# Cross attention: the output projection as three products of 16-bit halves, its left operand split on GpSimd

## The edit

The projection's two 32-bit products (one for each half of the 256 columns) become six 16-bit ones: high by high, high by low, low by high. The weights are scaled by 64 and split once, at the start; tanh of the gate is divided by 64 for it. The attention block `c_an` is split for each batch by GpSimd (`split_attention`), behind the mask, the context and the router's weights. Rooting and scaling of x1 (`normalize_pair`) move behind that. In the last body the projection of the batch before comes one step later.

```diff
+            def split_attention(b):
+                pool.wait_ge(s_an, b.n + 1)
+                pass_wait(pool, s_pass_pool)
+                pool.tensor_copy(anh[:, :], an[:, :]).then_inc(s_anh, 1)
+                pool.wait_ge(s_anh, b.n + 1)
+                pool.tensor_tensor(anl[:, :], an[:, :], anh[:, :], ALU.subtract).then_inc(s_anl, 1)
...
                 bias_x(b)
-                if has_three_before(b) and b.par:
-                    normalize_pair(b.before().before().before())
                 if later(b, 1):
                     widen_mask(later(b, 1))
                 if later(b, 3):
                     split(later(b, 3))
...
                     split_router(b.n - NB + TAIL - 2)
+                if not is_first(b):
+                    split_attention(b.before())
+                if has_three_before(b) and b.par:
+                    normalize_pair(b.before().before().before())
 
             pool.sem_inc(s_kept, 2)
             pool.memset(k.roots.one_half[:, :], 1.5).then_inc(s_pass_pool, 1)
             widen_mask(fixed(0))
+            pool.wait_ge(queries.s_weights, 96)
+            pool.tensor_scalar(woh[:, :, :], wo[:, :, :], WS, None, ALU.mult).then_inc(s_woh, 1)
             split(fixed(2))
             pool.wait_ge(s_tg, 1)
             batches(pool, body, TAIL)
             spread(fixed(NB - 1))
+            split_attention(fixed(NB - 1))
...
                 dve.scalar_tensor_tensor(out=x1_at(b), in0=p_a[0:SQ, b.par, 0:D],
-                                         scalar=k.tanh_g[0:SQ, 0:1], in1=xbias[:, b.par, :],
+                                         scalar=tgw[0:SQ, 0:1], in1=xbias[:, b.par, :],
...
                 if c == 0:
-                    pe.wait_ge(s_an, b.n + 1)
-                last = pe.matmul(p_a[0:SQ, b.par, 0:D], an[:, c * SQ:(c + 1) * SQ], wo[:, c, :],
-                                 start=c == 0, stop=c == DC - 1)
+                    pe.wait_ge(s_anl, b.n + 1)
+                for i, (a, w) in enumerate(((anh, woh), (anh, wol), (anl, woh))):
+                    last = pe.matmul(p_a[0:SQ, b.par, 0:D], a[:, c * SQ:(c + 1) * SQ], w[:, c, :],
+                                     start=c == 0 and i == 0, stop=c == DC - 1 and i == 2)
...
-            behind_last = {6: (turn_rden,), 11: (project, 0), 12: (project, 1)}
+            behind_last = {6: (turn_rden,), 12: (project, 0), 13: (project, 1)}
```

More of the change, by code:

```diff
@@ L398, in stage_cross @@
         an = m.sbuf("c_an", [P, DC * SQ])
+        anh, anl = (m.sbuf(f"c_an{n}", [P, DC * SQ], F16) for n in ("hi", "lo"))
+        woh, wol, tgw = cross.woh, cross.wol, cross.tgw
         x1s, xt = (m.sbuf(f"c_x1{n}", [SQ, 2, D]) for n in "st")
@@ L423, in stage_cross @@
         s_ch, s_cl = held.sem("c_s_ch"), held.sem("c_s_cl")
+        s_woh, s_wol, s_tgw, s_anh, s_anl = (held.sem(f"c_s_{n}") for n in ("woh", "wol", "tgw", "anh", "anl"))
         s_rd, s_rdx, s_r, s_rt, s_an, s_o, s_x1 = (
@@ L703, in start @@
                 elif n == 6:
+                    dve.wait_ge(s_woh, 1)
+                    dve.scalar_tensor_tensor(out=wol[:, :, :], in0=wo[:, :, :], scalar=WS, in1=woh[:, :, :],
+                                             op0=ALU.mult, op1=ALU.subtract).then_inc(s_wol, 1)
                     dve.wait_ge(s_bo, 1)
                     dve.wait_ge(queries.s_tanh, 1)
+                    dve.tensor_scalar(tgw[:, :], k.tanh_g[:, 0:1], 1.0 / WS, None, ALU.mult).then_inc(s_tgw, 1)
                     dve.tensor_scalar(tgbo[:, :], p_p[:, 0, 0:D], k.tanh_g[:, 0:1], None,
@@ L729, in body @@
                     if is_last(b):
-                        tail(b.before(), i - 12)
+                        tail(b.before(), i - 13)
             def rest():
+                dve.wait_ge(s_tgw, 1)
                 batches(dve, body)
@@ L942, in rest @@
                 pe.wait_ge(s_tg, 1)
+                pe.wait_ge(s_wol, 1)
                 batches(pe, body)
@@ L1841, in cross_inputs @@
     c.ones, c.bvb, c.tgbo = m.sbuf("c_ones", [P, P]), m.sbuf("c_bvb", [P, DC, P]), m.sbuf("c_tgbo", [P, D])
+    c.woh, c.wol = (m.sbuf(f"c_wo{n}", [P, DC, D], F16) for n in ("hi", "lo"))
+    c.tgw = m.sbuf("c_tgw", [P, 1])
     c.khi, c.klo = (m.sbuf(f"c_k{n}", [P, 2, DC, SK], F16) for n in ("hi", "lo"))
```

## What the kernel has to compute

```python
def xattn(q, k, v, mask, ...):                  # 32 batches, 100 queries, 361 keys, width 256, 16 heads of 16
    Q, K, V = q @ Wq.T + bq, k @ Wk.T + bk, v @ Wv.T + bv
    scores = where(mask, einsum('bhqd,bhkd->bhqk', Qm, Km) / 4, lowest)
    A = einsum('bhqk,bhkd->bhqd', softmax(scores), Vm)       # joined to (32, 100, 256)
    return einsum('bsd,ed->bse', A, Wo) + bo
x = x + tanh(g_xattn) * xattn(layernorm(x), ctx, ctx, mask, ...)    # x1
x = x + tanh(g_ffn) * ffn(layernorm(x), ...)
```

## Baseline

| what | before |
| --- | --- |
| time, median of 3 | 1897.52 us (1896.18 to 1899.59) |
| profiled execution | 1900.0 us, its span 1898.2 us |
| busy over the span | TensorE 97%, VectorE 77%, ScalarE 59%, GpSimd 56% |
| 95 to 300 us (205 us) | TensorE 205.00, VectorE 187.52, ScalarE 184.99, GpSimd 89.71 us busy |
| 300 to 400 us (100 us) | TensorE 100.00, VectorE 92.02, ScalarE 90.50, GpSimd 45.31 us busy |
| 400 to 560 us (160 us) | TensorE 158.09, VectorE 145.45, ScalarE 143.93, GpSimd 103.57 us busy |
| `c_an` formed by VectorE | 32 times, from 95.4 to 563.4 us: 468.0 / 31 = 15.1 us a batch |

### Profiler output for the unedited kernel

The page is one execution under the profiler, slowest core; times in us unless marked ns, Lnnn a source line. Parts: engine busy times, 40 slices in busy tenths (PEclk is TensorE's granted clock), DMA queues, the critical chain, the costliest instruction groups (busy, mean ns, idle before and its releaser), DMA issues. The chain is left out here.

```text
span 1898.2 us, 57704 instructions
## 1 busy us (share of the span) xinstructions
PE 1848.9 (97%) x13454; PEld 1140.1 (60%) x13454; DVE 1466.3 (77%) x4212; ACT 1127.3 (59%) x3581; POOL 1068.2 (56%) x1722
## 2 busy tenths in 40 slices
PE   5899999999989999999999999999999999999998
PEld 3588888888876554444444445545555555555543
DVE  6699999999978834555555566669999999999989
ACT  3699989899975444444444455445555555555543
POOL 4134453557631004666666666656676677767766
PEclk9999999999999999999999999999999999999999
DMA  5544445565513663000000032112222222222201
GB/s 159 142 123 123 122 122 129 129 155 141 125 44 138 253 271 122 28 14 28 28 28 28 28 114 64 59 59 81 73 67 81 73 75 73 76 72 74 75 22 57
DMA packets 161974, 174.22 MB, mean 92 GB/s; under 512 B 49905, under 2 KB 148594, under 8 KB 159858
## 3 DMA queue, kind: packets, MB, share of 16 engines
q1 hardware_dynamic: 159730, 165.05, 29.6%
q0 software_dynamic: 2176, 8.39, 1.3%
HBM read 112.41 MB, written 60.98 MB: 91 GB/s over the span
## 5 line engine op out<-in xcount | busy, mean ns | idle before, releaser
L1553 POOL TENSOR_TENSOR o_side<-o_side,o_tmp 128x256 f32 (+1 forms) x528 | 397.9, 754 | 196.1 <-POOL o_side L1553 73.4
L1322 PE MATMUL e_pv<-e_vw,e_xhi 128*128 (+1 forms) x1600 | 475.9, 379 | 1.2 <-ACT e_out L1250 1.2
L1260 ACT ACTIVATE big<-e_pv,gates 128x128 f32<-128x128 f32 x800 | 228.6, 369 | 280.0 <-PE e_pv L1322 278.5
L1681 ACT ACTIVATE o_tmp<-o_py,gates 128x256 f32<-128x256 f32 x528 | 222.4, 475 | 194.8 <-PE o_py L1753 135.0
L766 ACT ACTIVATE c_ex<-c_sm,c_nmax 100x361 f32<-100x361 f32 x512 | 302.3, 594 | 35.5 <-DVE c_nmax L650 21.9
L1753 PE MATMUL o_py<-o_whi,a_chi 128*128 128x512 f16 x800 | 305.3, 382 | 0.2
L1753 PE MATMUL o_py<-o_wlo,a_chi 128*128 128x512 f16 x800 | 304.4, 380 | 0.0
L1753 PE MATMUL o_py<-o_whi,a_clo 128*128 128x512 f16 x800 | 304.1, 380 | 0.0
L1322 PE MATMUL e_pv<-e_vw,e_xlo 128*128 (+1 forms) x800 | 303.2, 379 | 0.0
L650 DVE CUSTOM_DVE_ANT_0 c_sm<-c_ps,c_mbias 100x361 f32<-100x361 f32 x512 | 269.7, 528 | 35.4 <-PE c_ps L853 28.6
L1205 DVE TENSOR_SCALAR e_acc<-e_pv,gates 128x128 f32<-128x128 f32 x400 | 121.7, 346 | 224.6 <-PE e_pv L1322 224.5
(11 more groups left out here) (172 smaller groups left out, 3241.5 us busy)
## 6 DMA issues: line engine op xcount, KB each, us to landing
qk<-e_out SPq DMA_DIRECT2D x16, 1600.0 KB, 5.2
c_kst<-k_parts SPq DMA_DIRECT2D x128, 180.5 KB, 3.4
a_q<-qk SPq DMA_DIRECT2D x64, 200.0 KB, 2.4
a_k<-qk SPq DMA_DIRECT2D x64, 200.0 KB, 2.5
v<-e_out SPq DMA_DIRECT2D x20, 640.0 KB, 3.3
a_v<-v SPq DMA_DIRECT2D x64, 200.0 KB
c_ctx<-in_ctx_t SPq DMA_DIRECT2D x32, 361.0 KB, 3.7
e_wst<-in_v_w POOLq DMA_DIRECT2D x8, 1024.0 KB, 8.2
```

What stands on the lines that cost most here:

```text
L1260: act.activation(tmp[:, hh, e, :], p_v[:, hh, 1, e * PD:(e + 1) * PD], ACT.Copy, scale=gate).then_inc(s_av, 1)
L1322: last = pe.matmul(p_v[:, hh, half, :], a[:, c, bass.ds(t * P, P)], vw[:, bass.ds(col + (w * DC + c) * VW, 512)], start=j == 0, stop=j == ...
L1553: pool.tensor_tensor(side[:, x.t, :], side[:, x.t, :], tmp[:, slot(x, r), j, :], ALU.add).then_inc(s_pool, 1)
L1681: act.activation(tmp[:, slot(x, r), j, :], p_y[:, q, j, :], ACT.Copy, scale=gate).then_inc(s_av, 1)
```

## Expected

TensorE was taken to bound the cross attention, so waits there are lost: 90 + 31 - 6 + 2 = 117 us, or 2015 us, set at 2010 us as some waits may overlap; range 1965 to 2035 us.

## Timing with the edit

The edit cost 7.7% of the run time.

The changed kernel takes 2043.92 us (2042.51 to 2046.83) against 1898.5 us for the kernel before: a ratio of 1.0767, 95% interval 1.0753 to 1.078. The profiled execution has a span of 2045.0 us. The loss lies within the cross attention: `c_an` is formed 32 times, before from 95.4 to 563.4 us (468.0), after from 93.6 to 709.7 us (616.1), 148.1 us more. What follows the last one is as long as before: 1334.8 and 1335.3 us.

What follows compares the result with a forecast made beforehand.

Steps and rivals of the forecast that it cites:

- the place of the attention block's split in GpSimd's order: Cross attention: GpSimd reaches the block's split only behind a later context's split, which waits for the batch's last value product.
- TensorE has no slack, so each wait is lost: Cross attention: TensorE sets the pace, busy throughout three stretches, a batch taking about 15.1 us; waits there are lost.
- TensorE waits 2.1 us at each projection, 4.4 us with the selector's split and 6.3 us with the router's, 90 us in all: Projection waits for GpSimd's split: 2.1 us in batches 1 to 20, 4.4 in 21, 6.3 in 22 to 28; 90 us.
- the late rooting stops VectorE's residual for 3.1 us: Next batch's residual overwrites the scaling's input, so VectorE stops 3.1 us for the first scaling; 13 pairs, 31 us.
- TensorE's lead hides 0.7 us of it: Of VectorE's 3.1 us stop at the residual, TensorE's lead hides perhaps 0.7 us, leaving 31 us over 13 pairs.
- batch 29 waits for nothing, as it splits no context: Batches 29 to 31 split no context, so the 90 us of projection waits counted only batches 1 to 28.
- the waits are all there is to pay: Whole kernel: the sum held projection waits, VectorE's stops, the products' gain and the last split, with no clock term.
- the 16-bit products give back at most 0.2 us a batch: Projection on TensorE: the shorter products give back at most some 0.2 us a batch, 6 us.
- the last split adds 2 us: The last split of the attention block adds 2 us to the sum.

## Review

### Why the prediction was right in direction and too low in size

The forecast was 2010 us, with 2035 us as the upper end; 2043.92 us were measured, against 1898.5 us before. The main cause is the one it named: the place of the attention block's split in GpSimd's order. GpSimd works in order (it sat idle until 342.82 us with a block that had been formed at 340.54 us), and ahead of that split stands the split of a later context, which can't start before the last value product at step 12 of a body, while the projection that needs the block stands at step 14. With the block's split moved ahead of the context's, and the rooting of x1 put back ahead of both, all else as changed, the kernel took 1914.35 us; with the rooting alone put back it took 2032.45 us. The 118 us between the two are for the split's place, the half clock behind its waits included.

An interval below is the time from one batch's normalized attention block (`c_an`) to the next one's, 15.30 us before in most batches. Odd intervals are those with a rooting of x1.

- **That TensorE has no slack, so each wait is lost: right.** An even interval grew from 15.30 to 17.21 us, by what TensorE stands at the projection: 2.26 us between the scores and the projection in place of 0.19 us, less what the shorter products give back.
- **That TensorE waits 2.1 us at each projection, 4.4 us with the selector's split and 6.3 us with the router's, 90 us in all: right.** The spacing of starts gives 2.26 - 0.19 = 2.07 us, and TensorE's idle time is 4.51 us with the selector, 6.29 us with the router and 88.4 us in all.
- **That the late rooting stops VectorE's residual for 3.1 us: right; that TensorE's lead hides 0.7 us of it: wrong.** VectorE waited 3.11 us, and an odd interval is 20.25 - 17.21 = 3.04 us longer than an even one: the lead hid next to nothing. That is some 0.6 us more for each of 13 pairs, 8 us. Nor did the two waits overlap: both are in the 20.25 us in full.
- **That batch 29 waits for nothing, as it splits no context: wrong.** Its body still holds the last router's split ahead of the attention's, and behind them the late rooting: VectorE's residual started only at 674.05 us, after 2.13 us of idle time, TensorE stood for 1.97 us until 675.05 us, and its clock fell behind that (0.67 granted from 675 to 680 us): the interval took 19.72 us in place of 14.62 us. The rooting's place alone doesn't mend it: with the rooting put back this interval took 20.40 us, as TensorE then stood 4.40 us at the projection.
- **That the waits are all there is to pay: wrong, and the forecast had no such term.** TensorE's granted clock fell to 0.50, its 1.2 GHz level, in or behind the long waits (with a router's split: no product from 550 to 555 us, then 0.50 from 555 to 560 us), and the products behind ran at half speed. With the waits filled by products of no use, the granted clock stayed at 1.00 from 95 to 600 us and the kernel took 2033.89 us, 10 us less; by the intervals it is 12.8 us. The Trainium skill, page "TensorE: Matmul & The Clock Gate", section "What's actually happening", says that the array runs at 1.2 GHz when idle and at 2.4 GHz when busy; the trace agrees, with 0.50 and 1.00.
- **That the 16-bit products give back at most 0.2 us a batch: right.** With the split moved ahead, where nothing waits, an even interval takes 15.11 us with them, and 15.30 us before. With the old products put back and the new order kept, the kernel took 2055.87 us: they are not what costs.
- **That the last split adds 2 us: too much.** From the last `c_an` to the end it is 1335.3 us in place of 1334.8 us.

With the waits filled, the intervals grew by 135.3 us, against the 115 us (90 + 31 - 6) that the forecast had for them. Of these 20 us the pairs make up 8, batch 29 5.6 (its half clock included, as no wait was filled there) and the first batch about 2 (19.36 us in place of 15.27; the cause stays open); the rest is spread over the bodies with a router's or a selector's split. The steps that failed are the hidden lead (8 us), batch 29 (5 to 6 us) and the missing clock (10 to 13 us).

### What to carry to other kernels

When work moves to an engine that takes its orders in sequence, ask first what stands ahead of it and what that waits for. The engine may be idle half the time, as GpSimd was here (busy for 81 of the 170 us from 430 to 600 us), and still deliver late: an instruction with a late releaser holds all behind it. Count a wait on the bounding engine in full, by the spacing of starts around it and not by the idle column alone, and add what its clock loses behind the wait.

### What the runs showed of the hardware that was not expected

The clock fell after some of the short waits only. In an odd interval (20.25 us) the projection's wait of 1.89 us and the later one of 2.50 us (idle column) end at 405.08 and 411.99 us, and the granted clock stayed at 1.00 from 400 to 420 us. The same two waits, ending at 363.45 and 370.35 us, were followed by 0.50, and so was a single wait of 1.90 us that ends at 386.25 us (0.50 from 386.60 to 390.00 us). In or behind each of the seven waits of 6.3 us it fell. What decides between the cases with short waits was not settled.

A fallen clock costs less than its duration suggests. From 95 to 720 us the missing share of the clock adds up to 225 x 0.02 + 110 x 0.05 + 170 x 0.11 + 120 x 0.15 = 47 us. Filling the waits removed all but some 8 us of that (0.93 in the last 120 us), but gave back only 10 to 13 us. The traces show two reasons. TensorE stood still for part of the time: from 502.70 to 512.90 us, at 0.50, it was busy for 5.63 of 10.20 us. And where VectorE's wait for the scaled x1 ends later, a slow TensorE is hidden by it: from 482.20 to 489.00 us, at 0.50, TensorE was busy for 6.38 of 6.80 us, but VectorE then waited 1.90 us, in place of 3.13 us with the waits filled, and the interval took 22.88 us, against 23.03 us.
